# Low parts of the normed rows made in the first layer and kept in DRAM

**Profiler page.** One profiled execution on the slowest core, in us unless ns is written; L12 is line 12 of the kernel. 1 busy time (PEld: TensorE's weight loads), 2 busy tenths in 40 slices (PEclk: granted clock), 3 DMA queues, 4 the chain that ended last, 5 costly groups with the idle time before them and its releaser, 6 DMA issues.

```text
span 1656.8 us, 23019 instructions
## 1 busy us (share of the span) xinstructions
PE 1622.2 (98%) x8884; PEld 1394.5 (84%) x8884; DVE 1268.0 (77%) x1689; ACT 892.1 (54%) x992; POOL 689.6 (42%) x325
## 2 busy tenths in 40 slices
PE   8999999999999999999999898999999999999997
PEld 7889999999999989988988676788888888888876
DVE  6776787787878778797898877868677776767873
ACT  4335555555555455565656444455555555555654
POOL 5004344444444444444534422444444344444566
PEclk9999999999999999999999999999999999999999
DMA  9445444545544455653444434343333434333344
GB/s 264 139 147 141 134 132 130 150 137 147 143 133 134 141 146 140 173 158 111 154 145 134 159 108 133 108 138 104 118 127 117 129 108 140 109 125 123 121 142 151
DMA packets 181900, 227.62 MB, mean 137 GB/s; under 512 B 75040, under 2 KB 142496, under 8 KB 181792
## 3 DMA queue, kind: packets, MB, share of 16 engines
q1 hardware_dynamic: 181792, 226.15, 45.1%
HBM read 178.90 MB, written 30.44 MB: 126 GB/s over the span
## 4 chain that ended last, share of the span: by engine, by line
PE 89%; DVE 6%; issue 3%; ACT 1%; DMA 0%; POOL 0%; POOLq 0%; SPq 0%; DVEq 0%; ACTq 0%
PE ps_s L765 46%; PE ps_acc L937 20%; PE ps_acc L913 7%; PE ps_acc L915 7%; PE ps_acc L914 7%; DVE slots L1285 1%; DVE slots L1337 1%; PE ps_s L790 1%; DVE run L1301 1%; ACT slots L1123 1%; PE ps_s L896 1%; PE ps_s L902 0%; ACT vring L1051 0%; DMA vring<-x_rows 0%; DVE accs L1419 0%
## 5 line engine op out<-in xcount | busy, mean ns | idle before, releaser
L696 POOL TENSOR_TENSOR probs_lo<-slots,probs_hi 128x1024 fp32r<-128x1024 f32 x256 | 639.4, 2499 | 932.0 <-ACT probs_hi L1051 931.9
L765 PE MATMUL ps_s<-q_split,keys_hi 128*128 128x512 f32 x2048 | 646.6, 397 | 13.0 <-DVE slots L1285 6.8
L1123 ACT ACTIVATE slots<-slots 128x1024 f32<-128x1024 f32 x256 | 271.6, 1061 | 584.9 <-DVE slots L1337 584.8
L1285 DVE TENSOR_TENSOR slots<-ps_s,mask 128x512 f32<-128x512 f32 x512 | 345.5, 686 | 194.6 <-PE ps_s L765 191.1
L765 PEld LDWEIGHTS ps_s<-q_split,keys_hi 128*128 128x128 f32 x2048 | 372.3, 189 | 96.0 <-DVE slots L1285 10.1
L765 PE MATMUL ps_s<-q_split,keys_lo 128*128 128x512 f32 x1024 | 404.5, 395 | 0.0
L937 PE MATMUL ps_acc<-probs_hi,vring 128*128 128x512 f32 x1024 | 324.7, 398 | 0.4 <-issue 0.4
L1337 DVE TENSOR_TENSOR slots<-slots,ps_s 128x1024 f32<-128x1024 f32 x256 | 308.9, 1210 | 8.7 <-PE ps_s L902 8.0
L1301 DVE TENSOR_TENSOR run<-run,slots 128x1024 f32<-128x1024 f32 x220 | 313.3, 1424 | 0.9
L913 PE MATMUL ps_acc<-vring,probs_hi 128*128 128x258 f32 x1024 | 290.9, 284 | 0.0
L915 PE MATMUL ps_acc<-vring,probs_lo 128*128 128x258 f32 x1024 | 290.0, 283 | 0.0
(11 more groups left out here) (148 smaller groups left out, 894.0 us busy)
## 6 DMA issues: line engine op xcount, KB each, us to landing
vring<-v_kept SPq DMA_DIRECT2D x128, 514.0 KB, 3.5
vring<-rows_kept SPq DMA_DIRECT2D x112, 512.0 KB, 3.4
adj<-in_adj_dram SPq DMA_DIRECT2D x64, 256.0 KB, 3.8
v_kept<-vring SPq DMA_DIRECT2D x16, 514.0 KB, 3.6
rows_max<-in_L_gnn_masked_x_dram SPq DMA_DIRECT2D x16, 512.0 KB, 6.1
rows_kept<-vring SPq DMA_DIRECT2D x16, 512.0 KB, 3.8
xslab<-in_x_dram SPq DMA_DIRECT2D x8, 512.0 KB, 8.4
e_kept<-ebuf SPq DMA_DIRECT2D x8, 512.0 KB, 3.8
```

The source lines that it names most:

```text
L696: nc.gpsimd.tensor_tensor(probs_lo[:, SLOT[g]], pair_slot(g), f32(probs_hi[:, g % RING]), ALU.subtract).then_inc(p_lo, 1)
L765: last = nc.tensor.matmul(dst, lhs(i, h), rhs(j, h), start=n == 0, stop=n == len(terms) - 1)
L1123: nc.scalar.activation(pair_slot(g), pair_slot(g), ACT.Exp).then_inc(exped, 1)
L1285: nc.vector.tensor_tensor(slots[:, SLOT[g], par * QB:(par + 1) * QB], bank(n), mask[:, place % 2, par], ALU.add).then_inc(bank_done, 1)
```

**Starting point.**

| | before |
|---|---|
| median of 3 runs | 1658.13 us (1657.26 to 1658.22) |
| the profiled execution | 1658.71 us, span 1656.8 us |
| TensorE busy, share of the span | 1622.2 us, 98% |
| VectorE | 1268.0 us, 77% |
| ScalarE | 892.1 us, 54% |
| GpSimd | 689.6 us, 42% |
| DMA | 227.62 MB, mean 137 GB/s |
| `run<-run,slots` (128x1024, VectorE), mean of one | 1424 ns |
| copy `probs_hi<-slots` (128x1024, ScalarE), mean of one | 1059 ns |

**Task.**

```python
# layer 0 (local attention, a global and an edge term)
local = where(adj, (masked_x @ Wlq) @ (x @ Wlk).T * scale, -1e9)
res = softmax over [local, global, edge] applied to [x @ Wlv + blv, gV, eV]
x = layernorm(x + maximum(res, masked_x))
# layer 1
scores = where(adj.T, (x @ Wq.T) @ (x @ Wk.T).T, -1e30)
x = layernorm(x + softmax(scores) @ (x @ Wv.T))
```

**Change tried.** The first layer's blocks 0 to 5 (the rows of pairs 0 to 11) get their low part at the end of their own block: after the norm, ScalarE writes the high part of `accs` to `ebuf`, VectorE subtracts it from `accs` in place, and the result is stored to `lo_kept`. The block's load of `ebuf` (edge term) is three steps later, as the buffer is in use until then. In the second layer's first block, pairs 0 to 11 load the raw rows into the high half of the ring buffer, where ScalarE rounds them in place, and the low part by a second transfer into the other half; VectorE has no part in it. Pairs 12 to 15 are split as before, the low part one step later and at another place in VectorE's step. The output product of the first part is one step later.

```diff
--- before.py
+++ after.py
@@ -53,6 +53,7 @@
 
 
 EARLY = BLOCKS
+LO_BLOCKS = (LATE - STEPS) // 2
 FIRST = [*range(0, STEPS + 1, PAIRS), LATE, *range(STEPS + PAIRS, TOTAL, PAIRS)]
 PARTS = len(FIRST)
 END = [*FIRST[1:], TOTAL]
@@ -178,8 +179,10 @@
 
     for k in range(2):
         s = ended_at(step, 2 + k)
-        if s is not None and EARLY <= s < PARTS - 1:
+        if s is not None and EARLY < s < PARTS - 1:
             return s, 2 * k
+        if step == LATE + 2 + k:
+            return EARLY, 2 * k
     return None
 
 
@@ -349,6 +352,7 @@
 
         x1 = nc.dram_tensor("x1_rows", (N, D), F32).ap()
         v_kept = nc.dram_tensor("v_kept", (PAIRS, P, 2 * ROW), F32).ap()
+        lo_kept = nc.dram_tensor("lo_kept", (BLOCKS, P, QT * D), F32).ap()
         rows_kept = nc.dram_tensor("rows_kept", (PAIRS, P, 4 * D), F32).ap()
         e_kept = nc.dram_tensor("e_kept", (BLOCKS, P, QT * D), F32).ap()
         w1_kept = nc.dram_tensor("w1_kept", (2, P, 2 * H * D), F32).ap()
@@ -371,6 +375,8 @@
         in_rows = sem("in_rows")
         in_res = sem("in_res")
         out_v = [sem(f"out_v{k}") for k in range(RING)]
+        in_lo = [sem(f"in_lo{k}") for k in range(RING)]
+        out_lo = sem("out_lo")
         out_split = [sem(f"out_split{k}") for k in range(RING)]
         out_e = sem("out_e")
         out_w1 = sem("out_w1")
@@ -383,6 +389,8 @@
         ring_columns = sem("ring_columns")
         w_out_columns = sem("w_out_columns")
         wv_less = sem("wv_less")
+        x1_hi = sem("x1_hi")
+        x1_lo = sem("x1_lo")
         rows_hi = sem("rows_hi")
         rows_lo = sem("rows_lo")
         o_hi = sem("o_hi")
@@ -557,14 +565,23 @@
                 if g < STEPS + PAIRS:
                     sp.wait_ge(out_rows, 16 * (i // 2 + 1))
                     src = x1[i * 2 * P:(i + 1) * 2 * P, 0:D - 1].rearrange("(two p) d -> p two d", p=P)
-                    sp.dma_start(f32(ring_rows(g))[:, :, 1, 0:D - 1], src).then_inc(in_v[k], 16)
+                    part = 0 if g < LATE else 1
+                    sp.dma_start(f32(ring_rows(g))[:, :, part, 0:D - 1], src).then_inc(in_v[k], 16)
+                    if g < LATE:
+                        sp.wait_ge(out_lo, 16 * (i // 2 + 1))
+                        src = lo_kept[i // 2].rearrange("p (t d) -> p t d", t=QT)[:, i % 2 * 2:i % 2 * 2 + 2, 0:D - 1]
+                        sp.dma_start(f32(ring_rows(g))[:, :, 1, 0:D - 1], src).then_inc(in_lo[k], 16)
                 else:
                     sp.wait_ge(out_split[(STEPS + i) % RING], 16 * (i // RING + 1))
                     sp.dma_start(f32(vring[:, k, 0:4 * D]), rows_kept[i]).then_inc(in_v[k], 16)
 
             def store_split(g):
                 i, k = g % PAIRS, g % RING
-                sp.wait_ge(rows_lo, i + 1)
+                if g < LATE:
+                    sp.wait_ge(rows_hi, i + 1)
+                    sp.wait_ge(in_lo[k], 16 * ((g - STEPS) // RING + 1))
+                else:
+                    sp.wait_ge(rows_lo, g - LATE + 1)
                 if g < STEPS + RING:
                     sp.wait_ge(ring_columns, 2 * i + 2)
                 sp.dma_start(rows_kept[i], f32(vring[:, k, 0:4 * D])).then_inc(out_split[k], 16)
@@ -577,6 +594,7 @@
                 if b < BLOCKS:
                     sp.wait_ge(out_e, 16 * min(b + 3, BLOCKS))
                     wait_past(sp, res_used, b)
+                    wait_past(sp, out_lo, 16 * min(b, LO_BLOCKS))
                     sp.dma_start(ebuf[:], e_kept[b]).then_inc(in_edge, 16)
                     sp.wait_ge(bank_mm, banks.number("rows", min(b + 2, BLOCKS - 1), 1) + 1)
                 if b <= BLOCKS:
@@ -590,6 +608,10 @@
             def load_residual(b):
                 sp.wait_ge(edge_used, b + 1)
                 sp.dma_start(rows_of(ebuf), block_rows(x, b)).then_inc(in_res, 16)
+
+            def store_lo(b):
+                sp.wait_ge(x1_lo, b + 1)
+                sp.dma_start(lo_kept[b], ebuf[:]).then_inc(out_lo, 16)
 
             def store_rows(b):
                 sp.wait_ge(normed, b + 1)
@@ -616,8 +638,14 @@
                 b = block_at(t, -22)
                 if b is not None and 1 <= b < BLOCKS:
                     store_edge(b)
+                b = block_at(t, PAIRS + 14)
+                if b is not None and b < LO_BLOCKS:
+                    store_lo(b)
+                b = block_at(t, PAIRS - 1)
+                if b is not None and 1 <= b < BLOCKS - 1:
+                    load_epilogue(b)
                 b = BLOCKS - 1 if t == STEPS - 8 else block_at(t, PAIRS - 4)
-                if b is not None and t != STEPS - 4:
+                if b is not None and t != STEPS - 4 and (b == 0 or b >= BLOCKS - 1):
                     load_epilogue(b)
                 b = BLOCKS - 1 if t == STEPS else block_at(t, PAIRS + 4)
                 if b is not None and (b < BLOCKS - 1 or t == STEPS):
@@ -940,10 +968,13 @@
 
             def turned_waits(g):
                 s = part_of(g)
-                if g < STEPS + PAIRS:
-                    pe.wait_ge(rows_lo, g - STEPS + 1)
+                if g < LATE:
+                    pe.wait_ge(rows_hi, g - STEPS + 1)
+                    pe.wait_ge(in_lo[g % RING], 16 * ((g - STEPS) // RING + 1))
                     if g < STEPS + RING:
                         pe.wait_ge(ring_columns, 2 * (g - STEPS) + 2)
+                elif g < STEPS + PAIRS:
+                    pe.wait_ge(rows_lo, g - LATE + 1)
                 else:
                     pe.wait_ge(in_v[g % RING], 16 * (g // RING + 1))
                 pe.wait_ge(p_lo, g + 1)
@@ -1073,7 +1104,13 @@
             def split_high(g):
                 act.wait_ge(in_v[g % RING], 16 * (g // RING + 1))
                 rows = ring_rows(g)
-                copy(rows[:, :, 0, 0:D - 1], f32(rows)[:, :, 1, 0:D - 1]).then_inc(rows_hi, 1)
+                copy(rows[:, :, 0, 0:D - 1], f32(rows)[:, :, 0 if g < LATE else 1, 0:D - 1]).then_inc(rows_hi, 1)
+
+            def x1_high(b):
+
+                act.wait_ge(normed, b + 1)
+                act.wait_ge(out_e, 16 * min(b + 4, BLOCKS))
+                copy(rows_of(ebuf).bitcast(F32R), accs[:, :, 0:D]).then_inc(x1_hi, 1)
 
             def turned_high(s):
                 act.wait_ge(pv_mm, END[s])
@@ -1130,6 +1167,8 @@
             def acc_rows(b):
                 act.wait_ge(pv_mm, PAIRS * (b + 1))
                 wait_past(act, out_rows, 16 * b)
+                if 1 <= b <= LO_BLOCKS:
+                    act.wait_ge(x1_lo, b)
                 if b >= BLOCKS - 2:
                     act.wait_ge(bank_mm, banks.number("keys", 1, b - 1, 1) + 1)
                 for k in range(2):
@@ -1184,6 +1223,9 @@
                 b = block_at(t, PAIRS + 11)
                 if b is not None and b < BLOCKS - 1:
                     norm(b)
+                b = block_at(t, PAIRS + 12)
+                if b is not None and b < LO_BLOCKS:
+                    x1_high(b)
                 if STEPS <= t + 2 < STEPS + PAIRS:
                     split_high(t + 2)
                 if t == STEPS + 4:
@@ -1379,6 +1421,10 @@
                                                          in1=tile_of(ebuf, j), op0=ALU.mult, op1=ALU.add)
                 ins.then_inc(edge_used, 1)
 
+            def x1_low(b):
+                dve.wait_ge(x1_hi, b + 1)
+                nc.vector.tensor_tensor(rows_of(ebuf), accs[:, :, 0:D], rows_of(ebuf), ALU.subtract).then_inc(x1_lo, 1)
+
             def split_low(g):
                 dve.wait_ge(rows_hi, g - STEPS + 1)
                 rows = ring_rows(g)
@@ -1545,6 +1591,8 @@
                         running_max(s)
                 for p in shifts[:1]:
                     shift_scores(p)
+                if LATE <= t + 1 < STEPS + PAIRS:
+                    split_low(t + 1)
                 if keys_at(t):
                     keys_low(*keys_at(t))
                 if rows_at(t):
@@ -1589,8 +1637,9 @@
                     b = block_at(t, PAIRS + e)
                     if b is not None and b not in (BLOCKS - 1, 2 * BLOCKS - 1):
                         epilogue(b, e)
-                if STEPS <= t + 2 < STEPS + PAIRS:
-                    split_low(t + 2)
+                b = block_at(t, PAIRS + 13)
+                if b is not None and b < LO_BLOCKS:
+                    x1_low(b)
 
             dve.wait_ge(setup_mm, 1)
             nc.vector.tensor_copy(wlq_t[:], acc[:, 0].rearrange("p (h d) -> p h d", h=H)).then_inc(setup_dve, 1)
```

**Forecast.** VectorE was taken to bind where work goes away, TensorE for most of the span. From 1658.1 us, minus 21 (16.4 of waits, 5 of clock), plus 6 left over, plus 1 for added work: about 1644 us, range 1637 to 1652.

**Effect.** The edit saved 1.4% of the run time.

| | before | after |
|---|---|---|
| timed, median (range) | 1658.18 us (1657.26 to 1660.36, 4 runs) | 1635.37 us (1633.88 to 1636.57, 4 runs) |
| ratio, 95% interval | | 0.986 (0.9843 to 0.9877) |
| span of the profiled execution | 1656.8 us | 1633.9 us |
| TensorE busy | 1622.2 us | 1614.2 us |
| VectorE busy | 1268.0 us | 1249.4 us |

The kernel is faster by 22.8 us, just outside the forecast range of 1637 to 1652 us.

The account below looks back on a forecast made before the run.

Parts of the forecast that it names:

- Where the change acts, and the direction: Between 895 and 1030 us TensorE waits 16.4 us for VectorE, counted as time to win; chance 0.87 of ending faster.
- The engine that binds: Start of the second layer: VectorE binds at 7.48 us a pair; without wait and low part 3.5, below TensorE's 5.4.
- the 6 us left over: Of the 21 us about 6 stay: the last four low parts remain on VectorE, and block 7's close still queues there.
- The clock: TensorE's waits between 895 and 1030 us also lower its clock; 5 us counted for the whole stretch.
- The cost in the first layer: Six added high parts on ScalarE and six subtractions on VectorE, about 1.2 us each, mostly in slack; 1 us allowed.
- The ring by two transfers: Second layer: same rows in two transfers per pair, 256 KB more, should land within the two pairs it has.
- The way to end slower: Added subtraction meeting GpSimd's takes 3.4 us, ring transfers arrive late, TensorE stalls: about 1666 us; chance of slower 0.06.

**Why the prediction was wrong in size and right in direction.**

**The main cause.** In the second layer's first block VectorE made the low part of each pair's rows at the end of its step, right behind ScalarE's newest high part, and could add the next mask only after it. That closed a circle of VectorE and ScalarE: mask, shift, exp, high part of the probabilities, high part of the ring's rows, low part of the rows, next mask. Where it held, a turn took 7.48 us, and TensorE's 24 matmuls of a pair take about 5.6 us. It held for about half of the 16 pairs: eight low parts took 2.42 to 2.51 us, each after 0.31 to 2.73 us in which VectorE stood idle for ScalarE. The kernel before with nothing but its low parts made one step later, behind the shift of the scores, took 1637.03 us (with 1660.1 us unchanged in the same set of runs), for 1635.37 us with the whole change (1658.18 us). The low parts made ahead and stored in DRAM are thus not needed for the gain; taking them out of VectorE's step is one way to open the circle, and reordering is another. With the wait for ScalarE and ten idle subtractions of a low part's size put back into the changed kernel, the span was 12.3 us longer; with either alone 1.4 or 1.6 us, which is within what equal kernels differ by from set to set of runs. And with the last four low parts alone back at the old place it was 10.0 us longer.

**Where the change acts, and the direction: right.** The prediction took TensorE's waits for VectorE in this stretch (16.4 us) as the thing to win. Like for like they fell to 0.9 us.

**The engine that binds: half right.** It called VectorE the bound and compared its work per step, 3.5 us without the low part, with TensorE's. But before, VectorE was idle for up to 2.73 us ahead of each of the eight long low parts. What bound there was the latency round two engines. Both the low part and the wait were counted as falling out of the loop, which gave the right sign; but by a count of work the low parts had to leave VectorE, and with all 16 still on it in another order the kernel took 1637.03 us. About 4 us of the gain come before the circle, where VectorE was indeed busy without a break (9.97 of 10 us from 930 us on). TensorE's own pair, put at 5.4 us, is 5.6 us in this stretch (2.80 + 2.80 in its chain; the mean that the prediction used took in shorter matmuls), which changes nothing.

**The term that failed: the 6 us left over.** The prediction expected the last four low parts, and the closing work of the first layer's last block, to go on costing about 6 us. Of TensorE's waits 0.9 us were left, none of them at that closing work. The four low parts took 1.96, 0.68, 1.19 and 0.68 us in the changed kernel, without any idle time for ScalarE, as they too are made one step later. At their old place they cost 10.0 us of span, so their move was a large part of the gain, and the prediction mentioned it only in passing.

**The clock: too small.** The prediction counted 5 us. The granted clock of the ten windows of 10 us from 930 to 1030 us falls short of 1.00 by 0.17, 0.17, 0.16, 0.01 and 0.34 in five of them, 8.5 us in sum, and is 1.00 in all of them after. Part of this shortfall lies in time in which TensorE waited, so 8.5 us is an upper bound. Waits and clock give up to 15.5 + 8.5 = 24.0 us for the 24.2 us that the stretch became shorter. The two terms were 5.1 and up to 3.5 us better than forecast, which makes up the miss: 14 us forecast, 22.8 us measured.

**The cost in the first layer: not contradicted.** 1 us was allowed, and the second layer's first product starts 0.9 us later. That is no more than runs differ by: in the runs with the added operations it starts at 908.6 to 909.7 us, in those without them at 908.8 to 909.7.

**The ring by two transfers: right.** DMA moved 20.24 MB from 895 to 1000 us, 193 GB/s, and none of TensorE's waits in the stretch is one for the ring's transfers.

**The way to end slower, an added subtraction meeting GpSimd's in the first layer, did not come to pass, but the same meeting was at work elsewhere.** The six added subtractions took 1.21 us each. In the second layer before, GpSimd's low part of the probabilities started at 949.40 us and ran 2.35 us, to 951.75; VectorE's low part started 0.47 us later and ended at 952.29:

```profile
949.40 2.35 POOL L696 TENSOR_TENSOR probs_lo<-slots,probs_hi 128x1024 fp32r<-128x1024 f32 x1 [5.14 <-ACT probs_hi L1051]
```

The same subtraction takes 0.68 us where GpSimd's has ended or starts later. ScalarE's high part of the probabilities releases GpSimd, and its high part of the rows, next on ScalarE, releases VectorE: the old place sent the two into each other wherever VectorE stood waiting, 0.47 or 0.48 us apart in all eight long cases. With 0.68 us for its 2.34 (949.87 to 952.21) the circle would have been about 5.8 us, hardly over TensorE's 5.6. That is worked out, not run: no experiment kept the wait and took the meeting away, so how much of the gain is the open circle and how much the meeting avoided stays open. The Trainium skill, "SBUF — State Buffer", section "SBUF: two separate sides", says that a VectorE operation with two SBUF inputs and a GpSimd one that reads SBUF exclude each other for a whole instruction, whichever starts first. By that rule the low part should end about its own length after GpSimd's end, and the trace agrees: 0.54 us after it here, for a length of 0.68. Mask additions, with only one input in SBUF, kept their length: with the low parts a step later but at the end of the step, two that started at 944.31 and 945.61 us took 0.69 us each while GpSimd's ran from 944.09 to 946.52.

**What to carry to other kernels.**

Before taking work off an engine, follow the chain through one step: if it goes out to another engine and back and the engine idles in it, what has to be cut is the wait for the newest result, and using a result one step old, placed early in the step, costs no work. Count a circle by its latency, not by the busy time of each engine; wait and work may each cost next to nothing alone and 12 us together, here in part because the wait set the moment at which the work started, and with it its length. And look at what moves silently with a change: the four low parts that only changed place were worth 10 us.

**What the runs showed of the hardware.**

A 128x510 subtraction in SBUF took 0.65 to 0.69 us where GpSimd's 128x1024 one was not under way as it started. Where that one was, it ended 0.54 to 0.55 us after GpSimd's end, or took 0.68 us all the same if GpSimd's had 0.06 us left; its length ran from 0.9 to 2.9 us, 2.4 to 2.5 where GpSimd's had started 0.47 us ahead. So a wait ahead of an operation can change what the operation itself costs: of ten such subtractions seven took at most 0.69 us without the wait, and with it four in a row took 2.42 to 2.50 us.
